# Moving the transposes of x and of the selections in TensorE's order, and splitting x one tile further ahead

## The edit

TensorE's `transposes` of tile c + 2 moves from behind `sum_messages` to behind `transpose_mean`. xh and xl get three buffers in place of two. ScalarE makes xh and copies the transposed selections of tile c + 2 in place of c + 1; VectorE makes xl of c + 2 in place of c + 1, and the selection of c + 3 in place of c + 2. The places of these stages in the lists of ScalarE and VectorE stay.

```diff
--- before.py
+++ after.py
@@ -613,8 +613,8 @@
             sel16 = tb("sel16", [P, 3, FAST, P], F16)
             sel = tb("sel", [P, 3, FAST, P], F32R)
             sel_t = tb("sel_t", [P, 3, FAST * P], F32R)
-            xh = tb("xh", [P, 2, KC, P], F32R)
-            xl = tb("xl", [P, 2, KC, P], F32R)
+            xh = tb("xh", [P, 3, KC, P], F32R)
+            xl = tb("xl", [P, 3, KC, P], F32R)
             ah = tb("ah", [P, 2, D], F32R)
             al = tb("al", [P, 2, D], F32R)
             pre = tb("pre", [P, 2, FAST * D], F32)
@@ -874,7 +874,7 @@
                         return mm
 
                     def x_parts(c):
-                        return (lambda k: xh[:, c % 2, k, :]), (lambda k: xl[:, c % 2, k, :])
+                        return (lambda k: xh[:, c % 3, k, :]), (lambda k: xl[:, c % 3, k, :])
 
                     def mean_parts(c):
                         return ((lambda k: mh[:, c % 2, k * P:(k + 1) * P]), (lambda k: ml[:, c % 2, k * P:(k + 1) * P]))
@@ -946,8 +946,8 @@
 
                     pe.wait_ge(rows_placed, 96)
                     with pe.If(rounds["PE"] <= FAST):
-                        run(pe, ((0, spread_sources), (-1, transpose_mean), (0, hidden_gates), (-1, input_gates), (1, source_product), (0, sum_messages),
-                                 (2, transposes), (0, hidden_candidate)), -2, NT + 1)
+                        run(pe, ((0, spread_sources), (-1, transpose_mean), (2, transposes), (0, hidden_gates), (-1, input_gates), (1, source_product),
+                                 (0, sum_messages), (0, hidden_candidate)), -2, NT + 1)
                     with pe.Else():
                         in_turn(pe, (transposes, source_product, spread_sources, hidden_gates, sum_messages, further,
                                      transpose_mean, hidden_candidate, input_gates), further)
@@ -962,9 +962,9 @@
 
                     def x_high(u, c):
                         act.wait_ge(S["xt_done"], XS * u + (c + 1))
-                        if c >= 2:
-                            act.wait_ge(S["hn_done"], XS * u + (c - 1))
-                        nc.scalar.activation(xh[:, c % 2, :, :].rearrange("p k n -> p (k n)"), b_xt, ACT.Copy).then_inc(S["xh_done"], 1)
+                        if c >= 3:
+                            act.wait_ge(S["hn_done"], XS * u + (c - 2))
+                        nc.scalar.activation(xh[:, c % 3, :, :].rearrange("p k n -> p (k n)"), b_xt, ACT.Copy).then_inc(S["xh_done"], 1)
 
                     def silu(u, c):
                         act.wait_ge(S["pre_ready"], XS * u + (c + 1))
@@ -1028,7 +1028,7 @@
                         nc.scalar.activation(m_msg[:, :], m_pre[:, :], ACT.Silu).then_inc(S["m_silu_done"], 1)
 
                     with act.If(rounds["ACT"] <= FAST):
-                        run(act, ((-1, mean_high), (1, x_high), (1, copy_sel_t), (0, silu), (-5, second_norm), (2, widen_sel), (-1, gates),
+                        run(act, ((-1, mean_high), (2, x_high), (2, copy_sel_t), (0, silu), (-5, second_norm), (2, widen_sel), (-1, gates),
                                   (1, source_high), (-1, candidate), (0, scale_sum)), -2, NT + 5)
                     with act.Else():
                         in_turn(act, (widen_sel, x_high, copy_sel_t, source_high, silu, further, scale_sum, mean_high, gates, candidate,
@@ -1044,8 +1044,8 @@
 
                         dve.wait_ge(S["xh_done"], XS * u + (c + 1))
                         dve.wait_ge(S["selt_copied"], XS * u + (c + 1))
-                        nc.vector.tensor_tensor(xl[:, c % 2, :, :].rearrange("p k n -> p (k n)"), b_xt,
-                                                xh[:, c % 2, :, :].rearrange("p k n -> p (k n)"), ALU.subtract).then_inc(S["xl_done"], 1)
+                        nc.vector.tensor_tensor(xl[:, c % 3, :, :].rearrange("p k n -> p (k n)"), b_xt,
+                                                xh[:, c % 3, :, :].rearrange("p k n -> p (k n)"), ALU.subtract).then_inc(S["xl_done"], 1)
 
                     def add_destinations(u, c):
                         dve.wait_ge(S["pre_done"], XS * u + (c + 1))
@@ -1190,10 +1190,10 @@
 
                     with dve.If(rounds["DVE"] <= FAST):
                         run(dve, ((0, add_destinations), (-1, mean_low), (-5, shift_row), (-4, residual_stats), (-4, residual_stats_there),
-                                  (-2, gated_difference), (-4, residual_moments), (2, select), (-2, new_state), (1, x_low),
+                                  (-2, gated_difference), (-4, residual_moments), (3, select), (-2, new_state), (2, x_low),
                                   (-2, state_stats), (-2, state_stats_there), (-3, norm_gamma), (-2, state_moments),
                                   (-1, reset_gate), (-1, candidate_input), (0, number), (1, source_low), (0, inverse),
-                                  (-1, add_beta), (-3, residual)), -2, NT + 5)
+                                  (-1, add_beta), (-3, residual)), -3, NT + 5)
                     with dve.Else():
                         in_turn(dve, (select, x_low, source_low, add_destinations, further, number, inverse, mean_low, reset_gate,
                                       candidate_input, gated_difference, new_state, state_stats, state_stats_there, apart, state_moments,
```

## The computation

```python
h = jnp.concatenate([x[row], x[col]], axis=-1)
msgs = jax.nn.silu(h @ W1.T + b1) @ W2.T + b2
agg = segment_sum(msgs, row); cnt = segment_sum(ones, row)
agg = agg / (cnt + 1e-08)
gi = agg @ w_ih.T + b_ih
gh = x @ w_hh.T + b_hh
r = sigmoid(i_r + h_r)
z = sigmoid(i_z + h_z)
n = tanh(i_n + r * h_n)
x_new = (1.0 - z) * n + z * x
y = gamma * (x_new - mean) / sqrt(var + 1e-05) + beta
out = layernorm(x + y)
```

## Where the time went without the edit

| | |
|---|---|
| time, median of 3 runs | 3592.36 us (3591.85 to 3597.19) |
| profiled execution | 3598.29 us |
| its span | 3596.6 us |
| TensorE matmul busy | 3464.2 us (96%) |
| VectorE busy | 3199.6 us (89%) |
| ScalarE busy | 2216.7 us (62%) |
| GpSimd busy | 2647.2 us (74%) |
| chain that ended last | PE 76%, of it line 872 (all split products) 53% |

### One profiled run, no edit

One profiled execution on the slowest core, in us unless ns is written; L12 is line 12 of the kernel. 1 busy time (PEld: TensorE's weight loads), 2 busy tenths in 40 slices (PEclk: granted clock), 3 DMA queues, 4 the chain that ended last, 5 costly groups with the idle time before them and its releaser, 6 DMA issues.

```text
span 3596.6 us, 90585 instructions
## 1 busy us (share of the span) xinstructions
PE 3464.2 (96%) x23720; PEld 3071.5 (85%) x23721; DVE 3199.6 (89%) x10586; ACT 2216.7 (62%) x5589; POOL 2647.2 (74%) x3189
## 2 busy tenths in 40 slices
PE   6999999988999999999999999999999999999998
PEld 5777777767999999999999999999999999999997
DVE  6888888776999999999999999999999999999998
ACT  3555555545666666666666666666666666666665
POOL 4777777775777777777777777777777777777775
PEclk9999999998999999999999999999999999999999
DMA  4333333332222222222222222222222222222221
GB/s 130 136 135 135 135 135 135 134 112 70 76 76 73 73 76 76 74 75 73 76 76 74 72 76 76 74 73 74 76 75 74 73 75 76 74 74 73 76 76 55
DMA packets 200734, 312.60 MB, mean 87 GB/s; under 512 B 47542, under 2 KB 149718, under 8 KB 200696
## 3 DMA queue, kind: packets, MB, share of 16 engines
q1 hardware_dynamic: 144408, 209.29, 17.3%
q0 software_dynamic: 56288, 102.89, 10.2%
HBM read 208.78 MB, written 103.22 MB: 87 GB/s over the span
## 4 chain that ended last, share of the span: by engine, by line
PE 76%; DVE 1%; issue 0%; POOL 0%; ACT 0%; DMA 0%; SPq 0%; DVEq 0%; POOLq 0%; ACTq 0%
PE bank L872 53%; PE bank L926 4%; PE bank L918 3%; PE bank L917 3%; PE bank L906 3%; PE bank L932 2%; PE bank L907 2%; PE bank L861 2%; PE bank L896 2%; PE bank L934 1%; PE bank L863 1%; DVE sb_pre L1055 0%; DVE sb_xn L1094 0%; DVE sb_stats L1099 0%; DVE sb_cand_in L1078 0%
## 5 line engine op out<-in xcount | busy, mean ns | idle before, releaser
L1220 POOL DMA_INDIRECT sb_got<-xb_rows,sb_slot x782 | 777.3, 994 | 196.2 <-issue 193.1
L1233 POOL TENSOR_TENSOR sb_msg_l<-sb_msg,sb_msg_h 128x512 fp32r<-128x512 f32 x391 | 572.5, 1464 | 217.5 <-ACT sb_msg L977 209.4
L872 PE MATMUL bank<-sb_whh,sb_xh 128*128 128x512 f32 (+1 forms) x3128 | 706.2, 348 | 0.0
L583 POOL DMA_INDIRECT edge_table<-sb_pay,sb_index x586 | 577.2, 985 | 165.3 <-issue 116.9
L872 PE MATMUL bank<-sb_wc,sb_mh 128*128 128x512 f32 (+1 forms) x3128 | 679.4, 340 | 0.0
L872 PEld LDWEIGHTS bank<-sb_wc,sb_mh 128*128 128x128 f32 x3128 | 509.2, 189 | 72.7
L872 PEld LDWEIGHTS bank<-sb_whh,sb_xh 128*128 128x128 f32 x3128 | 477.6, 190 | 35.4
L872 PE MATMUL bank<-sb_wc,sb_ml 128*128 128x512 f32 (+1 forms) x1564 | 399.6, 336 | 0.0
L961 ACT ACTIVATE sb_mh<-bank 128x384 fp32r<-128x384 f32 x391 | 192.4, 492 | 334.9 <-PE bank L926 334.9
L872 PE MATMUL bank<-sb_whh,sb_xl 128*128 128x512 f32 (+1 forms) x1564 | 396.7, 335 | 0.0
L1008 ACT ACTIVATE sb_ah<-bank 128x256 fp32r<-128x256 f32 x391 | 150.2, 384 | 366.8 <-PE bank L872 366.8
(11 more groups left out here) (145 smaller groups left out, 9817.8 us busy)
## 6 DMA issues: line engine op xcount, KB each, us to landing
sb_xs<-in_x_dram SPq DMA_DIRECT2D x390, 128.0 KB, 2.0
out_dram<-sb_out_sb SPq DMA_DIRECT2D x390, 128.0 KB, 1.7
sb_x<-in_x_dram SPq DMA_DIRECT2D x97, 512.0 KB
xb_rows<-sb_rows SPq DMA_DIRECT2D x97, 512.0 KB
sb_got<-xb_rows,sb_slot POOLq DMA_INDIRECT x782, 2.9
edge_table<-sb_pay,sb_index POOLq DMA_INDIRECT x586
sb_whh_raw<-in_L_gnn_w_hh_dram SPq DMA_DIRECT2D x1, 768.0 KB, 12.5
sb_wih_raw<-in_L_gnn_w_ih_dram SPq DMA_DIRECT2D x1, 768.0 KB, 14.1
```

What stands on the lines that cost most here:

```text
L583: pool.indirect_dma_start(table, bass.IndirectOffsetOnAxis(ap=index[:, c % 2, n:n + 1], axis=0), pay[:, c % 2, n:n + 1], None, bounds_chec ...
L872: mm = nc.tensor.matmul(bank, left(k), right[:, k, a:z], start=first and n == 0, stop=last and n == 5)
L1220: pool.indirect_dma_start(got[:, c % 3, r * D:(r + 1) * D], None, xb_rows, bass.IndirectOffsetOnAxis(ap=slot[:, (c // GROUP) % 2, r, c % G ...
L1233: nc.gpsimd.tensor_tensor(msg_l[:, c % 2, :, :], msg[:, :, :], msg_h[:, c % 2, :, 0:D].bitcast(F32), ALU.subtract).then_inc(S["msg_l_done" ...
```

## On the chip

Run time went up by 2.3%.

| | before | after |
|---|---|---|
| time, median of 3 runs | 3592.36 us | 3676.66 us (3676.33 to 3676.66) |
| profiled execution's span | 3596.6 us | 3674.9 us |

The ratio is 1.023, 95% interval 1.0207 to 1.0253: slower, by 84 us in the medians and 78.3 us in the two spans (the execution profiled before took 3598.29 us, more than the median). That is 28 us above the forecast and 1.7 us above the upper end of its range.

What follows compares the result with a forecast made beforehand. TensorE was taken to bound the stage at 7.03 us per tile; a wait of about 0.22 less 0.08 us saved, over 391 tiles about 57 us, gave 3592 + 57 = 3649 us, range 3590 to 3675.

Steps and rivals of the forecast that it cites:

- TensorE bounds the stage: In the stage that the change touches, TensorE was taken as busy for 2737.8 of 2750.0 us, 7.03 us per tile.
- The slack is 0.22 us and 0.38 to 0.41 us are taken, so a wait of 0.17 to 0.25 us, part of it ahead of the spreading: Between message sum and the mean's transposes, less work than the mean's making needs: TensorE waits 0.17 to 0.25 us per tile.
- the strongest way to a gain: VectorE and ScalarE shorten the mean's chain by 0.2 us or more, no wait: 31 us gained, 3561 us; chance of faster 0.13.
- Two batches become one, so one exit of 0.08 us is saved: On TensorE, merging two transpose batches removes one long first matmul behind a batch (365 ns against 282), about 0.08 us.
- The extra tile ahead relaxes only waits that cost nothing: Splitting x one tile further ahead was claimed to relax only waits that cost nothing now, so no gain.

## Review

### Why the time was forecast nearly right, and where it was not

**The main cause.** The change makes the kernel 2.3% slower because it takes 0.38 us of transposes out of the stretch in which the mean of the messages is made. VectorE's counts, its subtraction for al, its reciprocal and ScalarE's scaling take 1.46 us from the start of the sum's last matmul, before and after. Counted from the weight load of that matmul, 0.11 us earlier, and with 0.05 us of handover, the mean's transposes can start to load 1.62 us after it; the work that is left to TensorE there would bring it to them after 1.42 us. In the changed kernel they load 0.05 us after the scaling ends, so it is the mean that they wait for. The step, which makes one tile, grows from 7.03 to 7.20 us. This is shown, not only argued. One idle matmul of 0.12 us per tile put into the stretch is free (ratio 1.0221 against 1.023). With VectorE's subtraction for al cut to 2 columns the step falls to 7.15 us (3648.0 us in all, ratio 1.0137). With the candidate's input, also VectorE's work, cut as well an ordinary step is 7.02 us, as before the change; the whole still took 3655.7 us (ratio 1.0157), as one step in six became 0.7 us longer, with VectorE's selections held up beside GpSimd's work. The same two cuts in the old order change nothing (ratio 0.9997).

**"TensorE bounds the stage": right before, no longer after.** Before, cutting both of VectorE's pieces of work that it could wait for changed nothing. After, the records still show it busy for 2815.6 of 2828.0 us, but 0.17 us of each step is waiting, hidden under records that overlap.

**"The slack is 0.22 us and 0.38 to 0.41 us are taken, so a wait of 0.17 to 0.25 us, part of it ahead of the spreading": right in size, not in place.** The chain of 1.46 us did not move by a hundredth; it did not get shorter either, as the strongest way to a gain had it. The stretch is 1.62 us where the work alone would be 1.42. The wait itself is thus 0.20 us, and 0.03 us of it comes back as the first transposes behind a wait pass a little faster (0.28 us from the mean's first weight load to that of x, against 0.31 without a wait). Of the 0.20 us, 0.12 lie ahead of the hidden candidate and 0.08 ahead of the mean's transposes. Ahead of the spreading there is none in an ordinary step: its weights load 0.06 us after al ends, just in time. Only with the candidate's input cut do 0.11 us move there.

**"Two batches become one, so one exit of 0.08 us is saved": wrong, and the one step of the sum that failed.** It rested on the first matmul behind a batch, 365 ns against 282 ns for the same shape, and took the 0.08 us between them for a toll on leaving a batch. They are the rest of the last transpose's own time. Before the change, the matmul behind the moved batch starts 0.08 us after the first of the two fp16 transposes, and the one behind it, 0.21 us later, where 0.12 is usual:

```profile
2009.22 0.28 PE L863 MATMUL bank<-sb_ident,sb_sel 128*128 128x128 f16 x2
...
2009.51 0.62 PE L872 MATMUL bank<-sb_whh,sb_xh 128*128 128x256 f32 x4
```

It is the same with the mean's three transposes: they start 0.11 us apart, the next product's first matmul starts only 0.03 us after the third, and 0.08 us later than usual comes the one behind it. In the merged batch the first transpose of x stands behind the third of the mean, and it starts 0.11 us after it: the 0.08 us are there again. So they belong to each transpose, in whatever company, and moved along instead of vanishing. The weight loads say the same. Before, in two batches (the mean's load starts at 2010.56):

```profile
2008.90 0.24 PEld L861 LDWEIGHTS bank<-sb_ident,sb_xs 128*128 128x128 f32 x2
...
2009.11 0.21 PEld L863 LDWEIGHTS bank<-sb_ident,sb_sel 128*128 128x128 f16 x2
...
2009.28 0.19 PEld L896 LDWEIGHTS bank<-sb_hn_bias,sb_ones 128*128 128x128 f32 x1
...
2010.87 0.77 PEld L872 LDWEIGHTS bank<-sb_whh,sb_xh 128*128 128x128 f32 x4
```

That is 0.38 us for the moved four and 0.31 for the mean's three. With both waits taken away the merged batch of seven spans 0.69 us (0.31 + 0.22 + 0.16), their sum, and the step is 7.02 us, with nothing saved. The Trainium skill, "TensorE: Matmul & The Clock Gate", section "LDWEIGHTS (loading the stationary operand)", puts a load at about its columns divided by 1.2, in ns; for 128 columns that is an estimate of 107 ns. The fp32 transposes agree within the rows' rounding (0.22 us for two, 0.31 to 0.32 for three); the two fp16 ones take less, 0.16 us. The same page, section "Weight-path perf modes — Fast Weight Load (FWL) and DoubleRow", has 128 weights of a type other than fp32 load by a faster path, and the trace agrees in the direction.

**A wait that was not seen.** The old transposes also stood between the input gates' last product and the hidden candidate, which needs the candidate's input from VectorE. That wait is new too, the 0.12 us per tile above. It adds nothing by itself: with the candidate's input cut to 2 columns and al whole the kernel took 3676.5 us, unchanged, since the mean's chain runs from the end of the sum no matter whether TensorE waits on the way. It sets the time only once the mean is early: it is the 0.12 us left when al alone is short.

**Every sixth step.** The forecast took all steps alike. At the turn of the loop, whose body has six steps, the changed kernel loses 0.13 to 0.18 us more, 11 us in all. There the spreading's weights load 0.30 us after those ahead of them and not 0.23, and the mean's transposes are followed by those of x not after 0.28 but after 0.43 us, of which 0.05 come back at the next load:

```profile
2014.62 0.30 PEld L872 LDWEIGHTS bank<-sb_whh,sb_xl 128*128 128x128 f32 x2
...
2014.92 0.19 PEld L906 LDWEIGHTS bank<-sb_ah,sb_sel_t 128*128 128x128 f32 x1
...
2015.49 0.31 PEld L926 LDWEIGHTS bank<-sb_ident,sb_mean 128*128 128x128 f32 x3
...
2015.92 0.20 PEld L861 LDWEIGHTS bank<-sb_ident,sb_xs 128*128 128x128 f32 x2
```

The kernel before shows no such step. With al alone cut next to nothing of it is left (7.15 to 7.17 against 7.15 us). With only the candidate's input cut it stands (7.32 against 7.20 us), and it stands with both cut (7.12 to 7.17 against 7.02 us), where TensorE no longer waits for either; there the transposes of x follow after 0.41 us:

```profile
1921.41 0.31 PEld L928 LDWEIGHTS bank<-sb_ident,sb_mean 128*128 128x128 f32 x3
...
1921.82 0.20 PEld L863 LDWEIGHTS bank<-sb_ident,sb_xs 128*128 128x128 f32 x2
```

So it came with the new order, and not simply with the wait for the mean. Its cause stays open.

**"The extra tile ahead relaxes only waits that cost nothing": right as far as the rows go.** No gain from it shows in any variant: the ordinary step never falls below 7.02 us. It was not tried without the extra tile.

Sum: forecast, a wait of 0.22 less 0.08 saved, 0.14 to 0.15 us per tile, 57 us. Measured: a wait of 0.17 net, nothing saved, 0.03 on average for the loop's turn, 0.20 us per tile, 78 us. The direction held, and so did the wait for the mean as its cause. The time fell 1.7 us above the range: the saving that did not come (31 us) and the loop's turn (11 us) both lay on the slow side, and that the net wait was 0.05 us smaller than forecast (20 us) offset part of them, which is luck.

### What to carry to other kernels

Work of a full engine between "A is done" and "the next thing that needs what others make of A" is also time for these others. Before moving it away, measure their chain and compare it with what is left; here 1.46 us stood against 1.68 with the moved work and 1.30 without. An engine that is busy for 99.6% in the records can still wait in each step: take the distance between two starts of the same instruction, and put in a small idle one to see whether it is free. And before a long first record behind a batch of small matmuls is booked as a saving, look at how soon after the last of the batch it starts: here it started 0.08 us early and was 0.08 us long.

### What the runs showed of the hardware

- From weight load to weight load, two fp32 transposes of 128 columns take 0.22 us, three 0.31 to 0.32, and two fp16 ones 0.16, in a batch of seven as in smaller ones. Matmuls of 256 columns start 0.12 us apart.
- The matmul behind a batch of transposes starts 0.03 us after the last of them, and the one behind it 0.08 us late (for 256 columns 0.21 us after it, against 0.12). A transpose in its place starts 0.11 us after the last.
- A matmul of 0.12 us per tile, added to an engine that is busy for 99.6% of the stage, cost nothing in 391 tiles.
- With a wait of 0.08 us ahead of the mean's three transposes they pass in 0.28 us in place of 0.31.
- At the turn of the loop the changed kernel loses 0.13 to 0.18 us and the kernel before nothing.
- VectorE's two fp16 selections took 1.64 us in place of 0.39 where GpSimd's subtraction of 1.21 us ran right behind its gather; that is so in 61 steps of one variant.
